# Two attention layers on eight cores: softmax sums inverted between two 32-by-32 transpositions, the last projection in four units with half of the residual on VectorE, another group norm chain and other filler products

**Trace summary.** How to read it: one execution, slowest core, us unless ns; L and a number is a source line. 1 busy time by engine, 2 the same in 40 slices (tenths; PEclk the granted TensorE clock), 3 DMA queues, 4 the chain that set the end, 5 groups by cost and what they waited for, 6 DMA issues and landing times.

```text
span 348.2 us, 4355 instructions; the slowest of 8 cores (339.1 to 348.2 us)
## 1 busy us (share of the span) xinstructions
PE 316.3 (91%) x1627; PEld 172.0 (49%) x1627; DVE 217.5 (62%) x299; ACT 239.0 (69%) x285; POOL 42.1 (12%) x46
## 2 busy tenths in 40 slices
PE   2799997999999999999799998599999999999980
PEld 1478985444443333334578897333333444333440
DVE  2859634428496949693954963541949494966470
ACT  1257544899699999996134854379999999999520
POOL 6624103040320000000002510300000000000000
PEclk9998555999999999999957955599999999999985
DMA  6207885597495979300000698565878788820021
GB/s 186 51 0 112 185 134 94 186 169 121 73 114 94 115 97 113 45 2 0 1 3 0 96 183 150 91 190 83 112 102 107 104 105 112 104 40 0 2 68 30
DMA packets 14268, 31.11 MB, mean 89 GB/s; under 512 B 3320, under 2 KB 5176, under 8 KB 14240
## 3 DMA queue, kind: packets, MB, share of 16 engines
q1 hardware_dynamic: 12416, 24.68, 48.0%
q0 software_dynamic: 1712, 6.01, 5.5%
q10 hardware_dynamic: 112, 0.07, 0.1%
HBM read 7.94 MB, written 6.03 MB: 40 GB/s over the span
## 4 chain that ended last, share of the span: by engine, by line
PE 79%; DMA 7%; DVE 6%; SPq 2%; ACT 2%; issue 2%; ACTq 0%
PE scores L591 32%; PE acc L602 27%; PE scores L537 6%; DMA q<-split 5%; PE scores L579 4%; PE scores L503 3%; DMA qk_bias<-in_L_qk_bias 2%; DVE inverses L898 2%; PE acc L579 2%; DVE late L908 2%; PE acc L547 2%; PE scores L618 1%; SPq L416 1%; ACT probs_ring L763 1%; DVE sums L896 1%
## 5 line engine op out<-in xcount | busy, mean ns | idle before, releaser
L763 ACT ACTIVATE probs_ring<-scores 128x1024 f32<-128x1024 f32 x192 | 185.9, 1022 | 33.8 <-PE scores L591 33.8
L591 PE MATMUL scores<-q,k 128*128 128x512 f32 x384 | 117.5, 430 | 7.8 <-DMA q<-split 7.8
L591 PEld LDWEIGHTS scores<-q,k 128*128 128x128 f32 x384 | 66.8, 193 | 95.0 <-issue 41.6
L602 PE MATMUL acc<-probs_ring,v 128*32 128x512 f32 x768 | 103.3, 610 | 1.2 <-ACT probs_ring L763 1.2
L881 DVE CAST q<-q 112x2048 fp32r<-112x2048 f32 x36 | 42.7, 1242 | 25.2 <-DMA q<-split 16.0
L898 DVE RECIPROCAL inverses<-sums 128x512 f32<-128x512 f32 (+1 forms) x14 | 40.6, 2897 | 0.5
L908 DVE TENSOR_TENSOR late<-acc,inverses 32x512 f32<-32x512 f32 (+3 forms) x56 | 34.2, 611 | 1.8
L896 DVE LOAD_MASK_SELECT sums<-acc x28 | 0.3, 9 | 55.6 <-PE acc L602 55.6
L602 PEld LDWEIGHTS acc<-probs_ring,v 128*32 128x32 f32 x768 | 15.2, 108 | 37.9 <-issue 32.4
L485 POOL CAST q_parts<-q_parts 32x1024 fp32r<-32x1024 f32 x12 | 12.4, 1034 | 101.1 <-ACT q_parts L725 100.2
L579 PE MATMUL scores<-q_parts,tables 96*128 96x192 f32 x96 | 20.7, 387 | 1.6 <-issue 1.6
(11 more groups left out here) (85 smaller groups left out, 203.6 us busy)
## 6 DMA issues: line engine op xcount, KB each, us to landing
q<-split SPq DMA_DIRECT2D x24, 256.0 KB, 5.7
scratch_h<-q POOLq DMA_DIRECT2D x8, 640.0 KB, 7.1
q<-scratch_h SPq DMA_DIRECT2D x80, 64.0 KB
k<-late SPq DMA_DIRECT2D x36, 128.0 KB, 8.0
q<-q_parts SPq DMA_DIRECT2D x12, 256.0 KB, 7.1
q<-q_parts SPq DMA_DIRECT2D x12, 128.0 KB, 7.4
q<-q SPq DMA_DIRECT2D x16, 64.0 KB
x<-in_x SPq DMA_DIRECT2D x4, 192.0 KB, 4.6
```

The source lines that it names most:

```text
L591: last = nc.tensor.matmul(dst[:, half(n)], t.k[p % 2][:, e, bass.ts(KEY_TILES[s], 128)], t.q[p % 2][:, KEY_TILES[s] % VARIANTS, e, half(n) ...
L602: last = nc.tensor.matmul(t.acc[p % 2][VW * m:VW * (m + 1), :], t.v[:, p, KEY_TILES[s], HD * e:HD * e + VW], probs[:, e, half(n)], start=( ...
L763: nc.scalar.activation(t.probs[n % P_RING][:, e, :], score_buffer(t, m)[:], ACT.Exp, bias=-SHIFT).then_inc(S.exp_done, 1)
```

**Old kernel.**

| | us |
|---|---|
| median of 3 runs | 349.47 (348.68 to 349.62) |
| the profiled execution | 349.95 |
| its span on the slowest core, core 0 | 348.2 |
| spans of the other cores | 339.1 to 346.6 |
| PE / ACT / DVE / POOL busy in the span | 316.3 / 239.0 / 217.5 / 42.1 |

**Task.**

```python
# x: (8, 32, 32, 192), 12 heads of 16, n = 1024 tokens; two layers:
x = x + attention_0(gn(x))
x = x + attention_1(gn(x))          # its qkv weights have low-rank adapters added
# gn: groups of C // 32 = 6 channels, mean and variance over all tokens of the group
g = v.reshape(B, H, W, 32, C // 32)
m = mean(g, axis=(1, 2, 4)); s = var(g, axis=(1, 2, 4))
gn = (g - m) / sqrt(s + 1e-5)
# attention
q, k, v = split(x @ qkv_w + qkv_b)  # 12 heads of 16
attn = (q * SCALE) @ k.T + rel_h[..., None] + rel_w[..., None, :]
out = softmax(attn) @ v
return out @ proj_w + proj_b
```

**Modification.**

`normalise` transposes the 128x512 accumulator in blocks of 32x32 (so that 32 queries stand on the partitions of a block, and the sums in one column of it), takes the reciprocals of those columns alone (two of 64x16), multiplies, and transposes back into the heads, for all pairs. The last projection is made in four units of 96x512. For channels 0 to 95 it is added to x on VectorE, which then takes their statistics from SBUF; for channels 96 to 191 x comes in by the product with the identity as before and ScalarE copies the result. In the group norm, the centring of chunk 0 moves to GpSimd, its rounded part is made from x in one instruction, the first layer's weights are rounded and split after the statistics and in a part for q and a part for k, and the tables' remaining part is made behind the copies of q on GpSimd. The products for the first two q/k units are taken in another order. The filler products of a layer, ahead of the mean, between mean and variance, and behind the variance, are 7, 1, 3 in layer 0 (3, 2, 4 before) and 2, 1, 3 in layer 1 (3, 3, 6 before), and layer 1's start without a wait for all of x. A range check of the inverses after each pair now reads 128x16 values.

```diff
-CLOCK = ((3, 2, 4), (3, 3, 6))
+CLOCK = ((7, 1, 3), (2, 1, 3))
 
...
-def scale_weights(nc, dve, t, io, W):
+def scale_bias(nc, dve, t, io, W):
 
     dve.wait_ge(W.w_loaded, weight_loads(io))
-    nc.vector.tensor_scalar(t.qk_bias[:, Q_SPLITS:], t.qk_bias[:, Q_SPLITS:], QSCALE, None, ALU.mult)
-    nc.vector.tensor_scalar(t.w[:, :, C:2 * C], t.w[:, :, C:2 * C], QSCALE, None, ALU.mult).then_inc(W.scaled, 1)
-
-
-def round_weights(nc, dve, t, W):
-
-    dve.wait_ge(W.scaled, 1)
-    nc.vector.tensor_copy(t.w_hi[:], t.w[:, :, 0:2 * C]).then_inc(W.w_hi_set, 1)
-
-
-def split_weights(nc, dve, t, W):
-
+    nc.vector.tensor_scalar(t.qk_bias[:, Q_SPLITS:], t.qk_bias[:, Q_SPLITS:], QSCALE, None, ALU.mult).then_inc(W.scaled, 1)
+
+
+def split_q_weights(nc, dve, t, io, W):
+
+    dve.wait_ge(W.w_loaded, weight_loads(io))
+    own = t.w[:, :, 0:C]
+    nc.vector.tensor_copy(t.w_hi[:, :, 0:C], own).then_inc(W.w_hi_set, 1)
     dve.wait_ge(W.w_hi_set, 1)
-    nc.vector.tensor_tensor(t.w_lo[:], t.w[:, :, 0:2 * C], t.w_hi[:].bitcast(F32), ALU.subtract).then_inc(W.w_split, 1)
+    nc.vector.tensor_tensor(t.w_lo[:, :, 0:C], own, t.w_hi[:, :, 0:C].bitcast(F32), ALU.subtract).then_inc(W.w_split, 1)
+
+
+def split_k_weights(nc, dve, t, io, W):
+
+    dve.wait_ge(W.w_loaded, weight_loads(io))
+    own = t.w[:, :, C:2 * C]
+    nc.vector.tensor_scalar(t.w_hi[:, :, C:2 * C], own, QSCALE, None, ALU.mult).then_inc(W.w_hi_set, 1)
+    dve.wait_ge(W.w_hi_set, 2)
+    nc.vector.scalar_tensor_tensor(t.w_lo[:, :, C:2 * C], own, QSCALE, t.w_hi[:, :, C:2 * C].bitcast(F32), ALU.mult, ALU.subtract
+                                   ).then_inc(W.w_split, 1)
...
+def centre_first(nc, pool, t, S):
+
+
+    pool.wait_ge(S.mean_copied, 1)
+    nc.gpsimd.tensor_scalar(t.centred[:, 0, :], t.x[:, 0, :], t.means[:, 0:1], None, ALU.subtract).then_inc(S.centred0, 1)
+
+
+def repeat_q(nc, pool, t, S):
 
     for p in range(PAIRS):
         pool.wait_ge(S.qk_hi, p + 1)
         nc.gpsimd.tensor_copy(t.q_parts[QPART:2 * QPART, p, :], t.q_parts[0:QPART, p, :].bitcast(F32)).then_inc(S.q_again, 1)
...
@@ -521,15 +539,18 @@
     keep_clock(clock[2])
 
 
-    PRODUCTS = [(0, 0, 0), (0, 1, 0), (1, 0, 0), (1, 1, 0), (0, 0, 1), (1, 0, 1)]
-    pe.wait_ge(W.w_hi_set, 1)
-    order = [(u, m) for ms in (range(4), range(4, 6)) for u in range(NHALF) for m in ms]
+    PRODUCTS = [(0, 0, 0), (1, 0, 0), (0, 1, 0), (1, 1, 0), (0, 0, 1), (1, 0, 1)]
+    order = [(u, m) for ms in ((0, 1), (2, 3), (4, 5)) for u in range(NHALF) for m in ms]
     order += [(u, m) for u in range(NHALF, QK_UNITS) for m in range(len(PRODUCTS))]
-    for i, (u, m) in enumerate(order):
+    if x_moved is not None:
+        pe.wait_ge(x_moved, NHALF)
+    for u, m in order:
         tile, n = divmod(u, NHALF)
         c, w_part, x_part = PRODUCTS[m]
-        if i == 1:
-            pe.wait_ge(W.w_split, 1)
+        if n == 0 and m == 0:
+            pe.wait_ge(W.w_hi_set, 2 if tile else 1)
+        if n == 0 and m == NC2:
+            pe.wait_ge(W.w_split, 2 if tile else 1)
         if u == 0 and x_part == 0 and w_part == 0:
             pe.wait_ge((S.x_hi0, S.x_hi1)[c], 1)
         if u < NHALF and x_part == 1:
...
-    def begin(m):
-
-        _, n, oc, queries = LAST_PIECES[m]
-        nc.tensor.matmul(last_piece(t, m), t.ident[0:CH, 0:CH], t.x[:, oc, queries], start=True, stop=False)
-        project(last_piece(t, m), oc, n, queries, 0, start=False, stop=False)
-
-
     pe.wait_ge(S.x_biased, NC2)
     pe.wait_ge(S.normalised, NHALF * (PAIRS - 1))
-    for m, (part, n, oc, queries) in enumerate(LAST_PIECES):
-        if m < len(LAST_PIECES) - 1:
-            begin(m)
-    for m, (part, n, oc, queries) in enumerate(LAST_PIECES):
-        if m == len(LAST_PIECES) - 1:
-            pe.wait_ge(S.x_moved, 1)
-            begin(m)
-        pe.wait_ge(S.normalised, NHALF * (PAIRS - 1 + part) + n + 1)
-        project(last_piece(t, m), oc, n, queries, 1, start=False).then_inc(S.proj_done, 1)
+    for u, (n, oc) in enumerate(LAST_UNITS):
+        project(last_unit(t, u), oc, n, half(n), 0, stop=False)
+    for oc in range(NC2):
+        if oc:
+            for n in range(NHALF):
+                nc.tensor.matmul(last_unit(t, NHALF * oc + n), t.ident[0:CH, 0:CH], t.x[:, oc, half(n)], start=False, stop=False)
+        for n in range(NHALF):
+            pe.wait_ge(S.normalised, NHALF * (PAIRS - 1) + n + 1)
+            project(last_unit(t, NHALF * oc + n), oc, n, half(n), 1, start=False).then_inc(S.proj_done, 1)
 
 
...
@@ -766,11 +780,12 @@
 
         nc.scalar.activation(t.warm[:], t.eps[:], ACT.Sqrt)
 
-        for m, (part, n, oc, queries) in enumerate(LAST_PIECES):
-            act.wait_ge(S.proj_done, m + 1)
+        for n in range(NHALF):
+            u = LAST_UNITS.index((n, 1))
+            act.wait_ge(S.proj_done, u + 1)
             if sums_used is not None:
-                act.wait_ge(sums_used, m + 1)
-            nc.scalar.activation(t.x[:, oc, queries], last_piece(t, m), ACT.Copy).then_inc(S.x_moved, 1)
+                act.wait_ge(sums_used, u + 1)
+            nc.scalar.activation(t.x[:, 1, half(n)], last_unit(t, u), ACT.Copy).then_inc(S.x_moved, 1)
 
 
...
@@ -838,23 +850,26 @@
         last = nc.vector.scalar_tensor_tensor(t.var_in[:, c:c + 1], deviation, deviation, t.moments[:, c, 1:2], ALU.mult, ALU.add)
     last.then_inc(S.var_ready, 1)
     if x_moved is not None:
-        dve.wait_ge(x_moved, NC2 * NHALF * LAST_PARTS)
-    for c in range(NC2):
-        nc.vector.tensor_scalar(t.centred[:, c, :], t.x[:, c, :], t.means[:, c:c + 1], None, ALU.subtract
-                                ).then_inc(S.centred, 1)
+        dve.wait_ge(x_moved, NHALF)
+    nc.vector.tensor_scalar(t.centred[:, 1, :], t.x[:, 1, :], t.means[:, 1:2], None, ALU.subtract).then_inc(S.centred1, 1)
     dve.wait_ge(S.std_done, 1)
     nc.vector.reciprocal(t.rstd[:], t.std[:]).then_inc(S.rstd_ready, 1)
     dve.wait_ge(S.rstd_ready, 1)
-    dve.wait_ge(S.centred, NC2)
-    nc.vector.tensor_scalar(t.x_hi[:, 0, :], t.centred[:, 0, :], t.rstd[:, 0:1], None, ALU.mult).then_inc(S.x_hi0, 1)
+    nc.vector.tensor_scalar(t.x_hi[:, 0, :], t.x[:, 0, :], t.means[:, 0:1], t.rstd[:, 0:1], ALU.subtract, ALU.mult).then_inc(S.x_hi0, 1)
     if "high" in hooks:
         hooks["high"]()
+    dve.wait_ge(S.centred1, 1)
     for n in range(NHALF):
         for c in range(NC2):
             if n == 0:
                 dve.wait_ge((S.x_hi0, S.x_hi1)[c], 1)
+                if c == 0:
+                    dve.wait_ge(S.centred0, 1)
             nc.vector.scalar_tensor_tensor(t.x_lo[:, c, half(n)], t.centred[:, c, half(n)], t.rstd[:, c:c + 1],
                                            t.x_hi[:, c, half(n)].bitcast(F32), ALU.mult, ALU.subtract).then_inc(S.x_lo, 1)
+
+    if "low" in hooks:
+        hooks["low"]()
 
     def split(i):
         src, high, low = split_places(t, i)
...
     def normalise(p):
 
-        acc = t.acc[p % 2]
         dve.wait_ge(S.pv_done, KTILES * (p + 1))
+        nc.vector.transpose(t.turned[:], t.acc[p % 2][:]).then_inc(S.turned, 1)
+        dve.wait_ge(S.turned, p + 1)
+        rows = [slice(NHALF * VW * e, NHALF * VW * (e + 1)) for e in range(2)]
+        squares = t.turned[:].rearrange("p (g r) -> p g r", r=VW)
+        for e in range(2):
+            nc.vector.reciprocal(t.inverses[rows[e], :], squares[rows[e], :, HD * (1 - e)]).then_inc(S.inverted, 1)
+        for e in range(2):
+            dve.wait_ge(S.inverted, 2 * p + e + 1)
+            nc.vector.tensor_tensor(t.divided[rows[0], :].rearrange("p (g r) -> p g r", r=VW)[:, :, HD * e:HD * (e + 1)],
+                                    squares[rows[e], :, HD * e:HD * (e + 1)],
+                                    t.inverses[rows[e], :].unsqueeze(2).broadcast_to((NHALF * VW, BANK // VW, HD)), ALU.mult
+                                    ).then_inc(S.divided, 1)
+        dve.wait_ge(S.divided, 2 * (p + 1))
         if p in (0, FULL_PAIRS):
             dve.wait_ge(S.keys[1], 16 * keys_loads(p + 1))
-        parts = LAST_PARTS if p == PAIRS - 1 else 1
-        for part in range(parts):
-            i, count = p + part, BANK // parts
-            cols = bass.ts(part, count)
-            for e in range(2):
-
-                block = slice(e * NHALF * VW, (e + 1) * NHALF * VW)
-                nc.vector.stream_shuffle(t.sums[block, cols], acc[block, cols], [HD * (1 - e)] * VW).then_inc(S.sums_spread, 1)
-            dve.wait_ge(S.sums_spread, 2 * (i + 1))
-            nc.vector.reciprocal(t.inverses[:, cols], t.sums[:, cols]).then_inc(S.inverted, 1)
-            dve.wait_ge(S.inverted, i + 1)
-            for e, rows in ((1, 2 * HD), (0, HD)):
-
-                for n in range(NHALF):
-                    if e == 0:
-                        dve.wait_ge(S.behind_set, NHALF * i + n + 1)
-                    block = slice((NHALF * e + n) * VW, (NHALF * e + n) * VW + rows)
-                    chunk, first = output_rows(p, n)
```

(144 more changed lines are left out.)

10 lines of the change are left out of this document (3 added, 7 removed).

**Forecast.** TensorE and ScalarE set the pace within the pairs, so only three stretches without overlap count: boundary, end of layer 1, head. Sum: 349.5 - 7.5 - 5 - 3 = 334.0 us, range 331.0 to 338.0.

**Outcome.** Change in run time: -3.9%.

| | before | after |
|---|---|---|
| median, us | 349.48 | 335.48 (334.3 to 337.0, 4 runs) |
| ratio of after to before, 95% interval | | 0.9608 (0.9556 to 0.9659) |
| span of the slowest core | 348.2 (core 0) | 332.4 (core 5) |
| spans of all cores | 339.1 to 348.2 | 327.8 to 332.4 |
| DVE / PE / ACT / POOL busy | 217.5 / 316.3 / 239.0 / 42.1 | 158.3 / 306.9 / 236.0 / 46.4 |

A forecast was written before the change was run, and what follows sets the result against it.

The forecast's parts named there:

- Within the pairs nothing is gained: Layers' pairs: TensorE and ScalarE set the pace, so cheaper normalising there frees only VectorE.
- Normalising on VectorE 3.2 us in place of 9: After the last product with v: transposition 0.65 us, reciprocals 0.4, multiplications 0.9, two transpositions 1.2; in all 3.2 us.
- TensorE then limits the end of a layer: Layers' boundary: the projection then limits; statistics end near 171.3 us instead of 176.5, a gain of 5 us.
- With fewer fillers the chain of mean, variance and rounding loses 3 us: Boundary, after the statistics: 8 us to the first q/k product, 4 of it fillers, become 4.5 to 5; 3 us gained.
- a part goes back to the low clock in q and k: Boundary: part of the gain is lost if TensorE's clock stays low for more of the 36 products; no size given.
- The end of layer 1, minus 5: Same sequence without statistics: last copy to x 8.3 us after the last product with v instead of 13.3; minus 5.
- The head (all that stands ahead of the first scores), minus 3: Kernel's start: q's weights behind the statistics let TensorE start near 14 us instead of 17.4, partly lost again; minus 3.
- The boundary: Between the layers: 5 us from normalising and projection plus 3 from the chain with fewer fillers, entered as minus 7.5.

**Why the prediction was right.**

The forecast was 334.0 us in 331.0 to 338.0; the median was 335.48. The main cause of the gain of 14.0 us is the new normalising. Put alone into the kernel before it gave 339.4 us (ratio 0.9706), three quarters of the gain; with the old shuffles and reciprocals put back into the changed kernel, in one part, it took 351.1 us, more than before. It works in two ways. VectorE is done sooner at the end of both layers, and TensorE no longer waits for it there. At the boundary between the layers (from the last exponential of layer 0 to the first finished q of layer 1) that wait of 1.5 us had been followed, on four of the eight cores, by a fall of TensorE's clock from 2.4 to 1.2 GHz which made the boundary 6.3 us longer (26.8 against 20.5 us). With normalising alone changed, the boundary took 18.4 us on all eight cores: 2.1 us less for the shorter chain, and the 6.3 us of the clock for the cores that set the time. What follows the last exponential of layer 1 went from 21.4 to 23.3 us over the cores to 19.5 to 19.9.

- *Within the pairs nothing is gained.* Right: the first layer's pairs took 105.0 to 106.4 us over the cores before and 105.0 to 106.5 after, although VectorE lost 59 us of work in the whole kernel (217.5 to 158.3).
- *Normalising on VectorE 3.2 us in place of 9.* Right in kind, 3.7 measured: the two transpositions back took 1.44 us for 1.2 and the reciprocals 0.53 for 0.4.
- *TensorE then limits the end of a layer; statistics complete 8.6 us after the last product with v, 5 us sooner.* Measured 9.1 and 4.7 us. That TensorE limits was shown by adding two products with the identity: 1.5 us later at both places.
- *With fewer fillers the chain of mean, variance and rounding loses 3 us, since 4 us of it are fillers.* The stretch did shrink (last statistics to first product of q and k, 8.0 to 4.8 us), but **this step failed in its cause**. The 4 us of six fillers in the trace of before were fillers at half clock; at full clock the same six take 2.17 us, and with them, in the kernel with normalising alone changed, the stretch is 3.9 us on all eight cores, where the changed kernel with its three has 3.7 on six cores and 4.8 on two. It shrank because the clock no longer fell ahead of it. Leaving out fillers won next to nothing there (with the old numbers in the changed kernel the first product of q and k came 0.05 us later on most cores) and cost time behind it: the clock then fell on all eight cores, 8 to 16 of the 36 products of q and k ran at half speed, and with the old numbers put back the kernel took 333.1 us, 2.4 less by the medians. That a part goes back to the low clock in q and k had been named, but it was more than leaving out fillers had won.
- *The end of layer 1, minus 5.* 22.6 to 17.7 us on the cores compared, minus 4.9. This too was sized from a core whose clock fell: the last copy of x came 13.3 us after the last product with v there, 12.0 on the four cores where it did not fall so early, and 8.9 after (8.3 forecast). So 3.1 of these 4.4 us are the shorter chain of normalising and projection, and 1.3 the clock.
- *The head (all that stands ahead of the first scores), minus 3.* Minus 3.4 on the cores compared, 55.0 to 56.9 us over the cores before and 50.5 to 53.6 after. Neither the fillers nor the centring on GpSimd brings it: with the old filler numbers in the changed kernel it was 50.9 to 54.5 us, with chunk 0 centred on VectorE 50.3 to 52.9, and with the new filler numbers alone in the kernel before 54.8 to 57.1. That it is the later rounding of the weights, as forecast, fits the timeline, but no run changed that alone.
- *A term that was missing:* beside GpSimd's centring, VectorE's centring takes 1.5 us for 0.7 and its rounding 1.6 for 0.8 on some cores, which starts q and k 1.1 us later there. With the centring on VectorE instead the kernel took 333.9 us, 1.5 less by the medians, with intervals that overlap a little.

The sum held partly by luck. The boundary was sized from core 0, the slowest, so the clock's share of 6.3 us was inside its 4 us of fillers and its late q and k; what the forecast won by leaving out fillers was in truth won by the clock no longer falling there, and it came in about the forecast size.

**What to carry to other kernels.**

Where a slow elementwise operation runs over replicated values, try it on the distinct values alone. Here the transpositions around it took 2.2 us where the copies by shuffle had taken 1.5, but the reciprocals fell from 3.4 to 0.5 us and the multiplications from 2.8 to 0.9. A wait in which TensorE idles can cost twice: once as it stands, and once more by half-speed work behind it, and on some cores only; so look at the granted clock of every core across a wait before crediting or blaming what follows it. Size filler products only after the waits have their final length: by the medians the same new numbers saved 3.4 us in the kernel before (350.1 to 346.7) and cost 2.4 us in the changed one (333.1 to 335.5), each at the edge of the noise.

**What the runs showed of the hardware.**

**One program, two clocks.** In the kernel before, cores with equal activity up to 172 us parted, four to half clock and four not (26.8 against 20.5 us for the boundary between the layers). With TensorE's wait there removed none of the eight fell; with a wait of 3.6 us, in the changed kernel with the old shuffles and reciprocals, all eight did. In the changed kernel TensorE waits 0.87 us for the statistics and on six cores another 0.8 to 1.9 us ahead of q and k, and all eight fell, 12 to 15 us after the last exponential; with the old numbers of fillers it waits 0.55 us and on one core another 0.76, and none fell before q and k were done.

**GpSimd and VectorE beside each other.** When GpSimd centres one half of x while VectorE centres the other, there are two outcomes, on one core at different times too: GpSimd 2.84 us and VectorE 1.54, or GpSimd 3.44 to 3.47 (3.41 when VectorE began first) and VectorE 0.74. Core 1 of the changed kernel at the boundary:

```profile
170.56 3.47 POOL L495 TENSOR_SCALAR probs_ring<-x,means 96x1024 f32<-96x1024 f32 x1 [76.61 <-DVE means L845]
170.65 0.74 DVE L854 TENSOR_SCALAR probs_ring<-x,means 96x1024 f32<-96x1024 f32 x1
```

On core 5 the starts were 0.11 us apart instead of 0.09, again with GpSimd first, and the outcome was the other one. The Trainium skill, "SBUF — State Buffer", SBUF: two separate sides, states that GpSimd and a VectorE instruction in a two-port performance mode take a shared pair of ports as an exclusive lock, that whichever starts first has it for the whole instruction, and that "the other fully blocks". The traces agree that one of the two takes longer each time, but not with a full block where VectorE is the slower: on core 5 its 1.55 us ran from 170.75 to 172.30, inside GpSimd's 170.64 to 173.48, at about half the speed of the 0.74 us. Nor does the first start decide it, as core 1 shows, where GpSimd began first and VectorE kept its 0.74 us.
